# A graph network's last stage: the output of each node tile moved into the attention loop

**Trace summary.** How to read it: one execution, slowest core, us unless ns; L and a number is a source line. 1 busy time by engine, 2 the same in 40 slices (tenths; PEclk the granted TensorE clock), 3 DMA queues, 4 the chain that set the end, 5 groups by cost and what they waited for, 6 DMA issues and landing times. The chain is left out here.

```text
span 2546.2 us, 47749 instructions
## 1 busy us (share of the span) xinstructions
PE 2003.1 (79%) x14338; PEld 1693.6 (67%) x14338; DVE 1458.0 (57%) x3333; ACT 1051.8 (41%) x2976; POOL 922.5 (36%) x884
## 2 busy tenths in 40 slices
PE   2888888888599999999988567777777777777772
PEld 1555555555379999999867356666667666666672
DVE  8999999999352111244232355555555555555555
ACT  5899999999331000011121333333333333333330
POOL 0022122212000000000000277777777777777771
PEclk9999999999699999999989555555555555555555
DMA  1467757766778887886745275555555555555541
GB/s 52 58 96 116 102 97 108 115 95 108 158 233 315 286 294 284 290 286 229 245 159 168 63 191 162 161 158 160 155 161 156 162 160 157 162 155 159 157 129 35
DMA packets 226412, 416.12 MB, mean 163 GB/s; under 512 B 131914, under 2 KB 151392, under 8 KB 216544
## 3 DMA queue, kind: packets, MB, share of 16 engines
q1 hardware_dynamic: 187485, 334.92, 48.8%
q0 software_dynamic: 38784, 79.48, 11.8%
HBM read 347.87 MB, written 66.43 MB: 163 GB/s over the span
## 5 line engine op out<-in xcount | busy, mean ns | idle before, releaser
L2230 POOL DMA_INDIRECT attention_windowed_vkv<-kv_dram,ttention_windowed_vsrc x808 | 778.1, 963 | 247.1 <-issue 218.0
L2313 PE MATMUL attention_windowed_vps_s<-attention_windowed_hot,attention_windowed_vmsg 128*104 128x32 f32 x1616 | 321.9, 364 | 273.3 <-DVE attention_windowed_vmsg L2370 272.5
L2313 PEld LDWEIGHTS attention_windowed_vps_s<-attention_windowed_hot,attention_windowed_vmsg 128*104 128x104 f32 x1616 | 295.6, 288 | 311.7 <-DVE attention_windowed_vmsg L2370 271.1
L651 ACT ACTIVATE add_edges_hot_lo<-add_edges_hot_lo,add_edges_parts 128x128 bf16<-128x128 bf16 x1616 | 487.3, 387 | 26.0 <-DVE add_edges_hot_lo L759 23.4
L689 PE MATMUL add_edges_ps_pair<-add_edges_hot,add_edges_hot_lo 128*128 128x300 bf16 x2424 | 441.9, 292 | 0.0
L2301 PE MATMUL attention_windowed_vps_e<-attention_windowed_vwe,attention_windowed_vattr 97*128 97x96 f32 x1616 | 404.3, 432 | 24.7 <-ACT attention_windowed_hot_T L2258 24.7
L1224 PE MATMUL graph_layers_acc<-graph_layers_w_tab,graph_layers_g 125*96 125x125 f32 x3750 | 417.7, 270 | 0.0
L1224 PEld LDWEIGHTS graph_layers_acc<-graph_layers_w_tab,graph_layers_g 125*96 125x96 f32 x3750 | 406.7, 163 | 0.0
L2301 PEld LDWEIGHTS attention_windowed_vps_e<-attention_windowed_vwe,attention_windowed_vattr 97*128 97x128 f32 x1616 | 368.9, 334 | 25.7 <-issue 25.7
L683 PE MATMUL add_edges_ps_pair<-add_edges_hot,add_edges_hot_lo 128*128 128x300 bf16 x808 | 238.3, 295 | 108.3 <-DVE add_edges_strip L790 62.7
L2263 ACT ACTIVATE attention_windowed_vmsg<-ttention_windowed_vscore 128x32 f32<-128x32 f32 x202 | 46.3, 229 | 656.8 <-DVE ttention_windowed_vscore L2366 653.6
(11 more groups left out here) (233 smaller groups left out, 2158.0 us busy)
## 6 DMA issues: line engine op xcount, KB each, us to landing
graph_layers_w_tab<-w_blocks SPq DMA_DIRECT2D x75, 1562.5 KB
graph_layers_c_tab<-c_blocks SPq DMA_DIRECT2D x75, 800.0 KB, 4.4
w_blocks<-add_edges_strip SPq DMA_DIRECT2D x25, 1562.5 KB, 17.6
attention_windowed_vattr<-in_attr_T SPq DMA_DIRECT2D x202, 192.0 KB, 2.7
attention_windowed_vdrow<-dstf_dram SPq DMA_DIRECT2D x202, 192.0 KB, 3.1
c_blocks<-add_edges_counts SPq DMA_DIRECT2D x25, 800.0 KB, 16.2
attention_windowed_vkv<-kv_dram,ttention_windowed_vsrc POOLq DMA_INDIRECT x808
ttention_windowed_q_rows<-q_dram SPq DMA_DIRECT2D x202, 18.0 KB, 2.6
```

Of the source, the lines that this page charges most:

```text
L651: done = nc.scalar.activation(hot_lo[s][:, 1 + part, j, :], hot_lo[s][:, 0, j, :], ACT.Copy, scale=parts[:, part, bass.ds(g * G + j, 1)])
L2230: nc.gpsimd.indirect_dma_start(out=kv[s][:, k, :], out_offset=None, in_=kv_dram, in_offset=bass.IndirectOffsetOnAxis(ap=src4[s][:, k:k + 1 ...
L2313: last = nc.tensor.matmul(ps_s[s % 2][:], msg[s][:, k, :], hot[s][:, k, :], start=k == 0, stop=k == Q4 - 1)
```

**Timings so far.**

| | before |
|---|---|
| time, median of 3 runs | 2552.53 us (2547.98 to 2553.19) |
| the profiled execution: its time, its span | 2550.31 us, 2546.2 us |
| PE busy | 2003.1 us (79%) |
| DVE busy | 1458.0 us (57%) |
| ACT busy | 1051.8 us (41%) |
| POOL busy | 922.5 us (36%) |

**Task.**

```python
E = (edge_attr @ We + be).reshape(-1, H, D)          # H = 8 heads, D = 12
src = K_h[src_idx]; dest = Q_h[dst_idx]
score = src * dest / jnp.sqrt(D) * E
score = jnp.exp(jnp.clip(score.sum(-1, keepdims=True), -5.0, 5.0))
msg = V_h[src_idx] * score
wV = segment_sum(msg, dst_idx, num_segments=N)
Z = segment_sum(score, dst_idx, num_segments=N)
h_out = wV / (Z + 1e-06)
...
x = _layernorm(x + h_out)                            # the kernel's output
```

**Modification.** Transposing, dividing, normalising and storing are done tile by tile inside the loop. In round i tile i-1 is handled: after quad 4's exponential ScalarE copies the tile's columns out of `sums_T` once quad 3 has been added; TensorE turns them ahead of quad 5's sums; VectorE divides and adds `x` after quad 5, finishes the variance after quad 6 and normalises after quad 7; ScalarE takes the square root after quad 7's exponential; SyncE stores the tile's 48 KB between its loads. The last tile is handled behind the last quad. The separate output phase, the copies to `total` and the barrier between the phases go away. The two statistics of a tile are combined by one `bn_aggr` in place of the small additions. VectorE's loop body now holds two rounds, and one round is taken out of TensorE's loop, two more out of SyncE's.

```diff
+            def store(t, half):
+                sp.wait_ge(out_ready, t + 1)
+                sp.dma_start(out[bass.ds(t * L, L), :], result[0:L, half, :]).then_inc(out_stored[half], 16)
...
-            with sp.Fori(1, ROUNDS) as i:
+            for i in range(3):
                 for s in range(SLOTS):
                     load(i, s)
+            with sp.Fori(0, (ROUNDS - 3) // 2) as h:
+                for half in range(2):
+                    store(2 * h + half, half)
+                    for s in range(SLOTS):
+                        load(2 * h + (half + 3), s)
...
+            def deviation(t):
+                act.wait_ge(var_ready, t + 1)
+                nc.scalar.activation(sd[0:L], mv[0:L, 1:2], ACT.Sqrt, bias=eps[0:L, 0:1]).then_inc(sd_ready, 1)
+            def take_tile(t, groups):
+                act.wait_ge(sums_added, groups)
+                if reaches(t, 1):
+                    act.wait_ge(turned_ps, t)
+                nc.scalar.activation(tile_T[:], sums_T[:, bass.ds(t * L, L)], ACT.Copy).then_inc(tile_ready, 1)
...
                 for s in range(SLOTS):
                     weigh(i, s)
                     indices(i + 1, s)
+                    if s == HALF_SLOTS:
+                        take_tile(i - 1, SLOTS * i + HALF_SLOTS)
+                    if s == SLOTS - 1:
+                        deviation(i - 1)
                     turned_hot(*later(i, s, 2))
...
+            def turn_sums(t):
+                pe.wait_ge(tile_ready, t + 1)
+                if reaches(t, 1):
+                    pe.wait_ge(turned_read, t)
+                nc.tensor.transpose(ps_o[0:L, 0:ROWW], tile_T[:], ident[0:ROWW, 0:ROWW]).then_inc(turned_ps, 1)
...
                     edges(*later(i, s, 1))
+                    if s == HALF_SLOTS + 1:
+                        turn_sums(i - 1)
                     add_up(i, s)
...
+            def divide(t, h, half):
+                dve.wait_ge(turned_ps, t + 1)
+                nc.vector.tensor_scalar(z[0:L], ps_o[0:L, D:ROWW], 1e-6, None, ALU.add)
+                dve.drain()
+                nc.vector.reciprocal(z[0:L], z[0:L])
+                dve.drain()
+                nc.vector.tensor_tensor(res[0:L].rearrange("p (h c) -> p h c", c=HD), ps_o[0:L, 0:D].rearrange("p (h c) -> p h c", c=HD),
+                                        z[0:L].unsqueeze(2).broadcast_to((L, HEADS, HD)), ALU.mult).then_inc(turned_read, 1)
+                dve.wait_ge(turned_read, t + 1)
+                nc.vector.tensor_tensor(res[0:L], x[0:L, bass.ds(t, 1), :].squeeze(1), res[0:L], ALU.add)
+                dve.drain()
+                nc.vector.bn_stats(st[0:L], res[0:L])
+            def variance(t, h, half):
+                dve.drain()
+                nc.vector.bn_aggr(mv[0:L], st[0:L]).then_inc(var_ready, 1)
+            def normalise(t, h, half):
+                dve.wait_ge(sd_ready, t + 1)
+                nc.vector.reciprocal(sd[0:L], sd[0:L])
+                dve.drain()
+                dve.wait_ge(out_stored[half], 16 * (h + 1))
+                nc.vector.tensor_scalar(result[0:L, half, :], res[0:L], mv[0:L, 0:1], sd[0:L], ALU.subtract, ALU.mult).then_inc(out_ready, 1)
...
                 for s in range(SLOTS):
                     attend(i, s)
                     prepare(*later(i, s, 2))
                     add(*later(i, s, -1))
                     weigh(i, s)
+                    if s >= HALF_SLOTS + 1:
+                        out_steps[s - HALF_SLOTS - 1](i - 1, h, half)
+            with dve.Fori(0, (ROUNDS - 1) // 2) as h:
+                for half in range(2):
+                    round_of(2 * h + (half + 1), h, half)
...
-            for n, t in enumerate(range(0, NT, 4)):
-                m = min(4, NT - t)
-                dve.wait_ge(turned_ps, n + 1)
-                nc.vector.tensor_copy(total[0:LANES, t:t + m, :].rearrange("p t c -> p (t c)"), ps_t[0:LANES, n % 2, 0:m * ROWW]).then_inc(turned_read, 1)
+            for step in out_steps:
+                step(NT - 1, (NT - 1) // 2, (NT - 1) % 2)
...
-def attention_out_lanes(nc, total, x, eps, out):
...
-                    attention_windowed(nc, a["attr_T"], a["we"], src_i, rel, minus_node, first_node, dstf_dram, kv_dram, q3_dram,
-                                       ident, total)
-                    attention_out_lanes(nc, total, x, eps, a["out"])
+                attention_windowed(nc, a["attr_T"], a["we"], src_i, rel, minus_node, first_node, dstf_dram, kv_dram, q3_dram,
+                                   ident, x, eps, a["out"])
```

More of the change, by code:

```diff
@@ L2140, in _, with attention_windowed @@
                 nc.vector.tensor_copy(kvq[:, t, :], acc[:, at:at + 3 * D]).then_inc(kvq_read[1], 1)
-def attention_windowed(nc, attr_T, we, src_i, rel, minus_node, first_node, dstf_dram, kv_dram, q3_dram, ident, total):
+def attention_windowed(nc, attr_T, we, src_i, rel, minus_node, first_node, dstf_dram, kv_dram, q3_dram, ident, x, eps, out):
     ctx = ExitStack()
@@ L2167, in attention_windowed @@
         sums_T = mem.sb("sums_T", [ROWW, Q_ROWS])
+        tile_T = mem.sb("tile_T", [ROWW, LANES])
+        z = mem.sb("z", [P, HEADS])
+        res = mem.sb("res", [P, D])
+        st = mem.sb("st", [P, 6])
+        mv = mem.sb("mv", [P, 2])
+        sd = mem.sb("sd", [P, 1])
+        result = mem.sb("result", [P, 2, D])
         ps_e = [mem.ps(f"vps_e{s}", [P, Q4, D]) for s in range(2)]
@@ L2170, in attention_windowed @@
         ps_s = [mem.ps(f"vps_s{s}", [ROWW, SPAN_Q]) for s in range(2)]
-        ps_t = mem.ps("vps_t", [P, 2, BANK])
+        ps_o = mem.ps("vps_o", [P, BANK])
         loaded = mem.sem("loaded")
@@ L2190, in attention_windowed @@
         turned_read = mem.sem("turned_read")
+        tile_ready = mem.sem("tile_ready")
+        var_ready = mem.sem("var_ready")
+        sd_ready = mem.sem("sd_ready")
+        out_ready = mem.sem("out_ready")
+        out_stored = [mem.sem(f"out_stored{k}") for k in range(2)]
         past_waits = mem.sem("past_waits")
         block = ctx.enter_context(nc.Block())
+        L = LANES
+        HALF_SLOTS = SLOTS // 2
         CLIP = 5.0 * float(np.sqrt(np.float32(HD)))
@@ L2210, in load @@
                 sp.dma_start(q_rows[:, s, :], q3_rows[bass.ds(at * QPARTS, Q_LANES), :]).then_inc(edges_landed[s], 16)
-            for s in range(SLOTS):
-                load(0, s)
-            with sp.Fori(1, ROUNDS) as i:
+            def store(t, half):
+                sp.wait_ge(out_ready, t + 1)
+                sp.dma_start(out[bass.ds(t * L, L), :], result[0:L, half, :]).then_inc(out_stored[half], 16)
+            for i in range(3):
                 for s in range(SLOTS):
                     load(i, s)
+            with sp.Fori(0, (ROUNDS - 3) // 2) as h:
[3 more added lines that the diff above has]
+                        load(2 * h + (half + 3), s)
             for s in range(NQ - SLOTS * ROUNDS):
                 load(ROUNDS, s)
+            for t in range(ROUNDS - 3, NT):
+                store(t, t % 2)
+            for half in range(2):
+                sp.wait_ge(out_stored[half], 16 * (1 + (NT + 1 - half) // 2))
         @block.gpsimd
@@ L2283, in _ @@
                     indices(ROUNDS, s)
+                if s == HALF_SLOTS:
+                    take_tile(ROUNDS - 2, SLOTS * (ROUNDS - 1) + HALF_SLOTS)
+                if s == SLOTS - 1:
+                    deviation(ROUNDS - 2)
                 if SLOTS * (ROUNDS - 1) + s + 2 < NQ:
@@ L2287, in _ @@
                 weigh(ROUNDS, s)
+            take_tile(NT - 1, NQ)
+            deviation(NT - 1)
         @block.tensor
@@ L2319, in _, with round_of @@
                 add_up(0, s)
-            with pe.Fori(1, ROUNDS) as i:
+            def round_of(i):
                 for s in range(SLOTS):
                     edges(*later(i, s, 1))
+                    if s == HALF_SLOTS + 1:
+                        turn_sums(i - 1)
                     add_up(i, s)
+            round_of(1)
+            with pe.Fori(2, ROUNDS) as i:
+                round_of(i)
             for s in range(NQ - SLOTS * ROUNDS):
@@ L2327, in _ @@
                 add_up(ROUNDS, s)
-            pe.wait_ge(sums_added, NQ)
-            for n, t in enumerate(range(0, NT, 4)):
[L2331 to L2336, removed]
+            turn_sums(NT - 1)
         @block.vector
@@ L2380, in add @@
                 nc.vector.tensor_tensor(sums_T[:, bass.ds(at, SPAN_Q)], sums_T[:, bass.ds(at, SPAN_Q)], ps_s[s % 2][:], ALU.add).then_inc(sums_added, 1)
+            def divide(t, h, half):
[19 more added lines that the diff above has]
+                nc.vector.tensor_scalar(result[0:L, half, :], res[0:L], mv[0:L, 0:1], sd[0:L], ALU.subtract, ALU.mult).then_inc(out_ready, 1)
+            out_steps = (divide, variance, normalise)
+            for half in range(2):
+                dve.sem_inc(out_stored[half], 16)
             prepare(0, 0)
@@ L2389, in _, with round_of @@
                 weigh(0, s)
-            with dve.Fori(1, ROUNDS) as i:
+            def round_of(i, h, half):
```

(6 more changed lines are left out.)

**Predicted.** The prediction took GpSimd's issuing of gathers to bound the attention loop, with the output stage bare at the end. 2552.5 - 29 (end) + 1 (slipping quads) = 2524 us, range 2515 to 2535.

**Outcome.** Change in run time: -1.3%.

The kernel takes 2518.52 us, median of 4 runs (2515.16 to 2519.86), against 2552.86 us before (4 runs, 2547.98 to 2554.55): a ratio of 0.9865 (95% interval 0.9853 to 0.9877), 31 to 38 us less. That is 1.3%: a small gain, but clear of the runs' scatter. The profiled execution took 2519.51 us with a span of 2517.7 us; before, 2550.31 and 2546.2 us.

A forecast was written before the change was run, and what follows sets the result against it.

The forecast's parts named there:

- The loop goes at the pace of GpSimd's gathers: Attention loop: GpSimd's issuing of gathers sets the pace, 5.07 us a quad; the 192.7 us between gathers are almost all issue.
- The added work is free: Inside the loop: about 2 us of VectorE and 3.2 us of ScalarE work per round fit into their idle time.
- 11.4 us of idle time a round: VectorE in the loop: 8 x 1.42 us per round spent idle for gathered rows, available for the added work.
- The 1 us allowed for slipping quads: In the loop: quads with added steps slip and VectorE catches up in the next ones; 1 us in all.
- What falls away at the end: about 29 us: Behind the last sums: of 33.6 us with only turning and output stage running, about 29 us fall away.
- The last tile's chain: At the end: one tile's copy, transposition, seven VectorE steps and square root stay, estimated at 4.5 us.
- the 10.5 us behind the last normalisation: At the very end: the store's landing and the end of the program stay at 10.5 us.
- The way to a slower kernel, stretched gathers (2558 us): In the loop: added work stretches gathers from 1.267 to 1.31 us, costing 35 us, giving 2558 us; chance of slower 0.03.

**Why the prediction was right.**

The main cause of the faster time: the output stage stood bare behind the last gather, and in the loop it fills time in which VectorE and ScalarE would wait for GpSimd. From the end of the last gather to the end of the program it was 52.6 us and is 19.3; the 1024 us of gathers became 1025.3.

- *The loop goes at the pace of GpSimd's gathers.* Right. 808 gathers take 778 us before the change and 779 us after it, and lie 0.30 us apart in both. The prediction called these gaps almost all issue; the row puts 21.7 of the 192.7 us down to VectorE's messages, but those gaps too are 0.30 us long, so no wait for a message shows. With six further VectorE operations behind every quad, about 1.8 us each time, the pace passed to VectorE: GpSimd waited 113.7 us for messages, the stretch from the first gather to the last grew by 123.7 us and the kernel took 2667.9 us. So VectorE's idle time was a budget with a limit, and the change stayed inside it.
- *The added work is free.* Right: without any output work in the loop (only the last tile was made) the kernel took 2518.4 us, with it 2518.5 us, and their ratios to the kernel before overlap. What the work takes of VectorE's time was put too low, though: about 2 us a round were forecast, but its idle time before a quad's first product fell from 290.3 to 221.0 us, 2.9 us in each of 24 rounds. The eight operations (the prediction counted seven) are busy for 1.8 us; the rest is for the most part what they wait for each other and for the root. Against 11.4 us of idle time a round it made no difference. The 1 us allowed for slipping quads met the measured 1.1 us by luck as much as by reason: with no output work in the loop the gathers' stretch was 5 us longer, so 1 us lies below what these runs can tell.
- *What falls away at the end: about 29 us.* The mechanism was right and the term too small: it was 33.3 us. The last tile's chain was put at 4.5 us and took 3.56; the 10.5 us behind the last normalisation were said to stay and became 7.3, mostly since the last store holds one tile in place of five: with five tiles in it again this end took 9.7 us. These are 4.3 of the 5.5 us between the 2524 us forecast and the 2518.5 us measured; the rest is inside the runs' scatter. The time lies inside the range of 2515 to 2535 us.
- *The way to a slower kernel, stretched gathers (2558 us).* It did not come: a gather took 963 ns before, 964 after, and 963 even with the extra work behind every quad; the longest, 970 ns, came in the two kernels with no output work in the loop.
- *The gain is not that the new steps are cheaper.* With the very same steps behind the loop the kernel took 2588.0 us, 39 us more than before the change: tile by tile they cost 2.81 us each when nothing covers them.

The Trainium skill, in "Perfetto Trace Analysis", section "Optimization Strategy", says that kernels can have several regimes with different most-contended engines, and that interleaving the regimes may help. The traces agree: a stretch paced by GpSimd and one paced by VectorE were laid over each other, and from the last sum to the last normalisation 33.6 us became 3.56.

The functions' tables were loaded 51 times at 1283 ns in the loop's stage, 65.5 us of ScalarE, and none of it reached the end: ScalarE's idle time before the exponentials fell from 656.8 to 559.4 us. The Trainium skill, in "ScalarE: Activation LUTs", section "Table sets: the hidden batching unit", has the rule to do all exponentials together and then all roots. By that rule the old order was the better one; here the measurement decides otherwise, because ScalarE was not the engine that set the pace.

**What to carry to other kernels.**

Look for the engine that paces a loop in that loop's own rows, not in the shares of the whole page: GpSimd was busy for 36% of the span and still set the time. Work behind such a loop is worth nearly its full length when it is moved into the other engines' idle time (here 30.1 of 33.6 us), even in a form that costs more by itself; count that idle time per round first, and remember that waits between small dependent operations use it up as well. Buffers that let the follower lag hide a burst, but if the average is exceeded the lag comes back bare at the end (38.6 us behind the last gather in place of 8.4).

**What had not been expected of the hardware.**

- A change of table cost ScalarE 1.28 us and no more: the load follows the operation before it at once, and the root follows the load. The timeline of ScalarE, of the kernel after:

```profile
2004.90 0.19 ACT L2274 ACTIVATE ttention_windowed_vsrc<-src_i 128x4 int32 x1
2005.11 1.28 ACT L2294 ACT_TABLE_LOAD   x1
2006.40 0.29 ACT L2294 ACTIVATE attention_windowed_sd<-attention_windowed_mv,eps 125x1 f32<-125x1 f32 x1
...
2008.16 1.28 ACT L2289 ACT_TABLE_LOAD   x1
```

  The second load, back to the exponential's table, starts before the exponential's input is there, so it too falls into idle time.
- Where its two-round loop returns to its start, VectorE stands still for 2.8 to 4.9 us ahead of the first product. With the extra work, where VectorE set the pace, 11 such stops took 47.5 us, all put down to issue, and 12 turns have 11 returns between them; the timeline of that kernel shows two of them, one turn apart:

```profile
2083.32 0.56 DVE L2418 TENSOR_TENSOR attention_windowed_vprod<-attention_windowed_vkv,attention_windowed_vps_q 128x384 f32<-128x384 f32 x1 [3.88 <-issue]
...
2177.69 0.56 DVE L2418 TENSOR_TENSOR attention_windowed_vprod<-attention_windowed_vkv,attention_windowed_vps_q 128x384 f32<-128x384 f32 x1 [4.05 <-issue]
```

  The stops do not need a VectorE that sets the pace. With no output work in the loop 10 are put down to issue, 32.5 us. The kernel after has 11, of 3.2 to 3.6 us, 81 us apart; one of them is put down to issue, and ten to query rows of TensorE that end just then:

```profile
2010.55 0.56 DVE L2414 TENSOR_TENSOR attention_windowed_vprod<-attention_windowed_vkv,attention_windowed_vps_q 128x384 f32<-128x384 f32 x1 [3.25 <-PE attention_windowed_vps_q L2350]
...
2091.68 0.56 DVE L2414 TENSOR_TENSOR attention_windowed_vprod<-attention_windowed_vkv,attention_windowed_vps_q 128x384 f32<-128x384 f32 x1 [3.46 <-PE attention_windowed_vps_q L2350]
```

  Half a turn later, at the same place of the other round, the product follows at once (2049.09 us). So the loop of two rounds, which came with the change, has a price that stayed hidden in VectorE's idle time. What it waits for is not shown, but one row bears on it: the queue that brings instructions moved 137 packets in the kernel after and 76 in the kernel before, whose VectorE loop holds one round (packets, MB, share; the kernel before first):

```profile
q14 instruction: 76, 0.62, 0.1%
...
q14 instruction: 137, 1.11, 0.2%
```

  Nearly all of the difference lies in this stage: 65 packets from 1470 to 2490 us after the change, 7 before it. That VectorE waits there for its instructions is likely by this, and not shown: the row does not say which engine's instructions they are, and no run had a loop of one round with the new work in it.
